# Folded triangle brought to its chunks by TensorE products instead of transfers and a partition shuffle, in a recommendation tower kernel

## The chip, the cores and the metric

The kernel runs on one core of a Trainium2 chip. The metric is the device time of one execution in microseconds (us). Matrix products run on TensorE (PE, its weight loads are PEld), which writes PSUM only; VectorE (DVE), ScalarE (ACT) and GpSimd (POOL) do the rest, and the SyncE queue (SPq) issues plain transfers. Every engine works through its own list in order and waits on semaphores, so an instruction that waits also holds back all that stands behind it.

## The reference

512 samples (B), 26 embedding tables, 32 interaction rows. Cut to what is computed:

```python
e = stack([tbl_f[ids[:, f]] for f in range(26)], axis=1)   # 512 x 26 x 64
x = layer_norm(dense_t @ Wd.T, gd, bd)                     # 512 x 128
y = layer_norm(einsum('bnd,ed->bne', e, Ws), gs, bs)
y = layer_norm(einsum('bne,pn->bep', y, Wsi), gsi, bsi)    # 32 rows of 128 per sample
T = concatenate([x[:, None, :], swapaxes(y, 1, 2)], axis=1)
Z = einsum('bnd,bmd->bnm', T, T)                           # 33 x 33 Gram matrix of each sample
out = layer_norm(Z[:, TRIL_I, TRIL_J] @ Wl.T, gl, bl)      # 528 entries below the diagonal
z = out * (arange(512) < 384)
h = maximum(concatenate([z, dense_t], axis=1) @ W_top1 + b_top1, 0.0)
h = maximum(h @ W_top2 + b_top2, 0.0)
y = h @ W_top3                                             # 512 x 1
```

The change concerns the step between `Z` and the product with `Wl`: the triangle's entries must lie along the 128 partitions before TensorE can contract over them.

## The kernel before, in words

The 512 samples are four groups (`g`, NG = 4) of 128. A group's 3328 embedding rows are 26 tiles of 128 rows, handled as 13 pairs; two pairs make a quad. A group is also four blocks (`m`) of 32 samples, and a block two halves.

- POOL issues one indirect gather per tile (104, line 376). Before every quad it waits until PE has transposed the quad three before it.
- Per quad: PE transposes the rows (`tu`, L416), ACT copies them (`embT`, L692), PE multiplies them for the row variances (`tu`, L424), DVE and ACT turn that into a scale, DVE scales the rows (`emb`, L972), and PE combines them with the weights of the interaction (`pc`, L441).
- Per block: ACT copies `pc` to `cs` (L702), PE projects it (`py`, L457 and L462), ACT squares, DVE sums and normalises it into `T` (L978, L987), and PE forms the Gram products of each pair of samples (`pz`, L477, eight products of 64 stationary columns and 67 moving ones per half block, put alternately into the PSUM partitions 0 to 63 and 64 to 127). ACT copies them to `gram` (L718), which has two buffers, one for even groups and one for odd.
- Per group: in `gram`, partition 32a + i holds row i of the Gram matrices of the 32 samples of set a (a = 0 to 3). The flat layer wants chunks: partition 32r + i, chunk k, holds the entries of column 4r + k. The 32 by 32 triangle is folded, so that only columns 0 to 15 are needed: where i is not below the diagonal, the entry is taken from row 31 - i and column 31 - c instead. `stack` on the SP queue does the move with 16 transfers (L353), the upright and the other half of the columns in one. Then `merge` on DVE turns the second half around within each 32 partitions (`stream_shuffle`, L997) and overwrites it under a mask with the first (L1000), into `zm`. `flat_layer` (L492, L496) is five products of 512 moving columns into the bank `pf`. Layer norm (L1012 to L1021), transposes (L502) and the three top layers (L509, L528, L542) follow in the same bank.
- For the last group nothing remains to hide a transfer: its stacking is 16 copies on POOL for the first half of the samples (L401), and then 16 copies spread over POOL, ACT and DVE (L404, L778, L1007).

What sets the order: each engine's list is written as a loop over ticks. A pair of tiles is four ticks, a group is 52, and `groups_at(tick, lag)` and its like say at which tick an operation of a group, block, quad or pair stands on that engine's list. The lists are not tied to each other, except by the semaphores. After the loop an explicit list ends the program; it contains the last two groups' flat layers. `merge` of the groups 0 to 2 is on DVE's list at lag 27, `flat_layer(g, 0)` on PE's at lag 34, for the groups 0 and 1; that of group 2 is the first entry of the list after the loop.

Of the kernel before, what the change touches and what calls it, by code (L numbers as in the profile page):

```python
# [7 lines left out]
ACT = mybir.ActivationFunctionType  # L8
# [5 lines left out]
P = 128  # L14
# [5 lines left out]
PR = 32  # L20
# [86 lines left out]

STACKING = 16 * 4 * 4

ACT_PARTS = [(1, 1), (1, 2), (1, 3), (3, 2), (3, 3)]  # L110
POOL_PARTS = [(2, 0), (2, 1), (2, 2), (2, 3)]
DVE_PARTS = [(a, r) for a in range(4) for r in range(4) if (a, r) not in ACT_PARTS + POOL_PARTS]

EARLY = NB // 2

# [9 lines left out]
def dlrm_tower(nc, t):  # L125
    ctx = ExitStack()
    with ctx:
# [29 lines left out]
        z = [sb(f"z{i}", [P, 2, 4, KC, NB]) for i in range(2)]  # L157
# [16 lines left out]
        wsT = proj_w[:, P:]  # L174
        wc = sb("wc", [P, P])
# [73 lines left out]
        z_done = sem("z_done")  # L249
        f_done = sem("f_done")  # L250
# [19 lines left out]
        gram_ready = sem("gram_ready")  # L270
        f_sd_ready = sem("f_sd_ready")
# [34 lines left out]
        stacked = [sem(f"stacked{i}") for i in range(2)]  # L306
        late_stacked = sem("late_stacked")
        linear_ready = sem("linear_ready")
        turned = sem("turned")
# [18 lines left out]
        def layer2(g, m):  # L328
            return PF[:, P * m:P * m + P] if g < NG - 1 else [PF, PZ][m][:, 0:P]
# [7 lines left out]
        def _(sp):  # L337
# [25 lines left out]
        def _(pool):  # L363
# [38 lines left out]
            pool.wait_ge(gram_ready, NG * QUARTERS)  # L402
            for a, r in POOL_PARTS:
                i = pool.tensor_copy(z[last % 2][PR * r:PR * r + PR, :, a, :, EARLY:], folded(last, a, r, slice(EARLY, NB)))  # L404
            i.then_inc(late_stacked, 1)

        @block.tensor
        def _(pe):
# [71 lines left out]

            def flat_layer(g, k):
                if k == 0:

                    pe.wait_ge(merged, g + 1)
                    pe.wait_ge(zx_xs_ready, g + 1)
                    if g < NG - 1:
                        wait_if_any(pe, y_ready, g)
# [106 lines left out]
            for tick in range(END):  # L594
                for g in groups_at(tick, 59, NG - 2):
                    mlp1(g, 1)
                for m in blocks_at(tick, 16):
                    gram_products(m, 0)
                for g in groups_at(tick, 41, NG - 2):
# [3 lines left out]
                for g in groups_at(tick, 75, NG - 2):  # L603
                    mlp2(g)
                for i in quads_at(tick, -8):
                    spread_products(i)
                if tick == 4:
                    x_sums()
                for m in blocks_at(tick, 4):
                    project(m)  # L610
                for step in pairs_at(tick, 1):
                    combine(step)
                for m in blocks_at(tick, 19):
                    gram_products(m, 1)
                for g in groups_at(tick, 68, NG - 2):
                    mlp1(g, 3)
                for g in groups_at(tick, 41, NG - 2):
                    flat_layer(g, 2)
                for g in groups_at(tick, 46, NG - 2):
                    flat_layer(g, 3)  # L620
                for g in groups_at(tick, 53, NG - 2):
                    z_transposes(g)
                if tick == 19:
                    folded_weights()
                for g in groups_at(tick, 66, NG - 2):
                    mlp1(g, 2)
                for g in groups_at(tick, 47, NG - 2):
                    flat_layer(g, 4)
                for i in quads_at(tick, -13):
                    transposes(i)  # L630
                for g in groups_at(tick, 80, NG - 2):
                    mlp3(g)
                for g in groups_at(tick, 58, NG - 2):
                    mlp1(g, 0)
# [3 lines left out]
            flat_layer(last - 1, 0)  # L638
            combine(STEPS - 4)
            spread_products(QUADS - 1)  # L640
            combine(STEPS - 3)
            flat_layer(last - 1, 1)
            project(end - 1)
            flat_layer(last - 1, 2)
            flat_layer(last - 1, 3)
            combine(STEPS - 2)
            combine(STEPS - 1)
            gram_products(end - 2, 0)
# [3 lines left out]
            gram_products(end - 1, 0)  # L652
            mlp1_dense(last, 0)
            z_transposes(last - 1)
            gram_products(end - 1, 1)
            mlp1(last - 1, 0)
            gram_products(end, 0)
            mlp1_dense(last, 1)
            gram_products(end, 1)
            mlp1(last - 1, 1)  # L660
            mlp1(last - 1, 2)
            mlp1_dense(last, 2)
            mlp1(last - 1, 3)
            for k in range(5):
                flat_layer(last, k)
            mlp1_dense(last, 3)
            mlp2(last - 1)
            z_transposes(last)
            mlp3(last - 1)
            for k in range(4):  # L670
                mlp1_rest(last, k)
# [4 lines left out]
        def _(act):  # L676
# [97 lines left out]
            def late_stack(g, samples):  # L774

                act.wait_ge(gram_ready, QUARTERS * (g + 1))
                for a, r in ACT_PARTS:
                    i = act.activation(z[g % 2][PR * r:PR * r + PR, :, a, :, samples], folded(g, a, r, samples), ACT.Copy)  # L778
                i.then_inc(late_stacked, 1)
# [385 lines left out]
```

## Time and profile before

| | |
|---|---|
| median of 3 runs | 200.68 us (197.92 to 201.56) |
| the profiled execution | 199.84 us, span 198.0 us |
| what lies around the span | 1.84 us |
| mean granted TensorE clock | 0.94 |
| PE idle in the span | about 39 us |

The span goes from the first to the last instruction of the profile; the 1.84 us around it is start and end of the execution. The page's second part cuts the span into 40 slices of 4.95 us and gives each engine's busy share in tenths:

```profile
PE   0556587998497694899999948999999299989984
POOL 1877877777777777777777761567700000361000
PEclk9999999999969978589999996999999859999999
```

PE is nearly full from slice 16 (80 us) on, except for slices 23 and 31 and the last one. The row PEclk is the clock that the throttle granted.

### The profile page before, as it was taken

How to read it: one execution, taken by the hardware profiler on the slowest of the kernel's cores; microseconds unless marked ns; L12 is line 12 of the kernel's file. 1: busy time of each engine (PE TensorE's matmuls, PEld its weight loads, DVE VectorE, ACT ScalarE, POOL GpSimd, SP SyncE). 2: the span in 40 equal slices, each digit the busy share in tenths (PEclk: the TensorE clock that was granted, in tenths of full speed). 3: DMA queues.
4: the chain of work that ended last, by engine and by line, in shares of the span. 5: the costliest groups of instructions: out<-in, count | busy, mean ns of one | idle time of the engine just before them, and what ended most of it. 6: DMA issues, size and time to landing. Idle time of an engine off the chain costs nothing.

```text
span 198.0 us, 3366 instructions
## 1 busy us (share of the span) xinstructions
PE 158.7 (80%) x1221; PEld 108.5 (55%) x1221; DVE 120.2 (61%) x326; ACT 77.1 (39%) x222; POOL 108.7 (55%) x139
## 2 busy tenths in 40 slices
PE   0556587998497694899999948999999299989984
PEld 0544443465256352556696726569886164677673
DVE  1652749678919772957854829679473675838300
ACT  3032024255435522253725423346465032654062
POOL 1877877777777777777777761567700000361000
PEclk9999999999969978589999996999999859999999
DMA  5499111111111232111112320111122000000000
GB/s 179 137 304 364 26 27 26 22 31 27 28 30 27 53 79 58 27 27 27 31 24 55 71 60 7 30 19 25 29 51 53 13 3 0 2 3 0 0 3 0
DMA packets 9730, 9.78 MB, mean 49 GB/s; under 512 B 3665, under 2 KB 7377, under 8 KB 9458
## 3 DMA queue, kind: packets, MB, share of 16 engines
q0 software_dynamic: 3328, 3.41, 9.9%
q1 hardware_dynamic: 5954, 5.18, 8.4%
q10 hardware_dynamic: 432, 0.97, 1.5%
q8 instruction: 10, 0.16, 0.4%
q14 instruction: 6, 0.05, 0.1%
HBM read 7.98 MB, written 0.00 MB: 40 GB/s over the span
## 4 chain that ended last, share of the span: by engine, by line
PE 42%; POOL 19%; SPq 14%; issue 8%; DMA 6%; DVE 6%; ACT 5%; ACTq 0%
POOL emb L376 18%; SPq L353 14%; PE pf L492 6%; PE pf L509 6%; PE pz L477 6%; PE pc L441 5%; PE tu L424 4%; PE py L462 3%; DMA z<-gram 3%; PE py L492 2%; DMA index_parts<-index_parts_dram 2%; ACT zT L743 2%; PE tu L416 2%; PE pf L496 1%; DMA emb<-tables_dram,rows_at 1%
## 5 line engine op out<-in xcount | busy, mean ns | idle before, releaser
L376 POOL DMA_INDIRECT emb<-tables_dram,rows_at x104 | 100.6, 967 | 37.4 <-issue 30.7
L441 PE MATMUL pc<-wbd,emb 128*128 128x192 f32 (+4 forms) x128 | 30.4, 340 | 3.6 <-DVE emb L972 3.6
L441 PEld LDWEIGHTS pc<-wbd,emb 128*128 128x128 f32 x128 | 21.1, 214 | 16.2 <-issue 9.2
L978 DVE TENSOR_REDUCE y_ms<-ysq 128x16 f32<-128x512 f32 x32 | 20.4, 680 | 14.5 <-ACT ysq L707 14.5
L424 PE MATMUL tu<-mbd,embT 128*128 128x128 f32 x104 | 20.0, 320 | 6.5 <-ACT embT L692 6.1
L477 PE MATMUL pz<-T 128*64 128x67 f32 x512 | 23.0, 234 | 1.6 <-DVE T L987 1.5
L707 ACT ACTIVATE ysq<-py 128x512 f32<-128x512 f32 x32 | 17.4, 595 | 17.6 <-PE py L462 17.5
L477 PEld LDWEIGHTS pz<-T 128*64 128x64 f32 x512 | 18.5, 141 | 9.7 <-issue 5.9
L424 PEld LDWEIGHTS tu<-mbd,embT 128*128 128x128 f32 x104 | 15.4, 211 | 11.7 <-ACT embT L692 10.4
L492 PE MATMUL pf<-wl,zm 128*128 128x512 f32 x24 | 16.2, 769 | 6.7 <-ACT y_row L762 3.8
L987 DVE TENSOR_TENSOR T<-py,y_r 128x512 f32<-128x512 f32 x32 | 20.6, 688 | 0.6
L401 POOL COPY z<-gram 32x128 f32<-32x128 f32 x16 | 4.6, 289 | 27.7 <-ACT gram L718 27.1
L958 DVE TENSOR_TENSOR prod<-tu,emb 128x256 f32<-128x256 f32 x26 | 10.9, 419 | 14.3 <-PE tu L424 14.1
L462 PE MATMUL py<-cs,wg 64*128 64x512 f32 x64 | 18.1, 648 | 0.0
L416 PE MATMUL tu<-proj_w,emb 128*128 128x128 f32 x52 | 12.6, 314 | 5.8 <-DMA emb<-tables_dram,rows_at 5.8
L718 ACT ACTIVATE gram<-pz 128x268 f32<-128x268 f32 x32 | 12.5, 390 | 9.4 <-PE pz L477 9.2
L697 ACT ACTIVATE u_sd<-u_ms 128x4 f32<-128x4 f32 x26 | 5.4, 207 | 27.2 <-DVE u_ms L964 27.2
L702 ACT ACTIVATE cs<-pc 128x512 f32<-128x512 f32 x16 | 9.5, 596 | 13.9 <-PE pc L441 13.9
L416 PEld LDWEIGHTS tu<-proj_w,emb 128*128 128x128 f32 x52 | 7.4, 160 | 10.2 <-DMA emb<-tables_dram,rows_at 7.0
L692 ACT ACTIVATE embT<-tu 128x256 f32<-128x256 f32 x26 | 9.8, 377 | 6.3 <-PE tu L416 6.3
L972 DVE TENSOR_TENSOR emb<-emb,u_r 128x256 f32<-128x256 f32 x26 | 11.1, 425 | 0.9
L961 DVE TENSOR_REDUCE u_sum<-prod 128x4 f32<-128x256 f32 x26 | 10.9, 420 | 0.9
(140 smaller groups left out, 208.0 us busy)
## 6 DMA issues: line engine op xcount, KB each, us to landing
emb<-tables_dram,rows_at POOLq DMA_INDIRECT x104, 2.5
z<-gram SPq DMA_DIRECT2D x48, 32.0 KB
w<-w_dram SPq DMA_DIRECT2D x1, 1280.0 KB, 6.1
wl<-wl_dram SPq DMA_DIRECT2D x1, 1024.0 KB, 5.1
denseT<-denseT_dram ACTq DMA_DIRECT2D x1, 512.0 KB, 5.1
w<-w_dram SPq DMA_DIRECT2D x1, 512.0 KB, 6.6
comb_w<-comb_w_dram ACTq DMA_DIRECT2D x1, 311.0 KB, 3.3
sel<-sel_dram SPq DMA_DIRECT2D x1, 240.0 KB, 5.2
```

The lines of the kernel that those rows point to most:

```text
L353: sp.dma_start(z[g % 2][PR * r:PR * r + PR, :, a, :, samples], folded(g, a, r, samples)).then_inc(stacked[g % 2], 16)
L376: pool.indirect_dma_start(emb[:, 2 * pair + half, :], None, t["tables"], bass.IndirectOffsetOnAxis(ap=rows_at[:, 2 * g + half, j:j + 1], a ...
L416: mm = pe.transpose(TU[i % NTU][:, P * half:P * half + P], emb[:, 4 * i + 2 * half:4 * i + 2 * half + 2, :].rearrange("p t d -> p (t d)"), ...
L424: mm = pe.matmul(TU[i % NTU][:, QUAD + P * half:QUAD + P * half + P], embT[:, i % 2, P * half:P * half + P], mbd[:, :], start=True, stop=True)
L441: mm = pe.matmul(PC[m % NPC][:, :, :].rearrange("p b c -> p (b c)")[:, col:col + n], of, wbd[:, :, :].rearrange("p b c -> p (b c)")[:, at: ...
L462: mm = pe.matmul(PY[half][:, :, :].rearrange("p b c -> p (b c)"), wg[at, :], cs[at, m % 2, :, :].rearrange("p b c -> p (b c)"), start=Fals ...
L477: mm = pe.matmul(PZ[2 * PR * h:2 * PR * h + 2 * PR, ITEMS * b:ITEMS * (b + 1)], of[:, 0:2 * PR], of, start=True, stop=True)
L492: pe.matmul(f_bank(g)[:, :], zm[g % 2][:, k, :, :].rearrange("p a b -> p (a b)"), wl[:, k, :], start=(k == 0), stop=False)
L707: act.activation(ysq[:, half, :, :], PY[half][:, :, :], ACT.Square, scale=float(PR) ** -0.5).then_inc(ysq_ready, 1)
L718: act.activation(gram[:, g % 2, :, SLOTS * q:SLOTS * (q + 1)], PZv, ACT.Copy).then_inc(gram_ready, 1)
L978: dve.tensor_reduce(y_ms[:, m % 2, half, :], ysq[:, half, :, :], AX_X, ALU.add).then_inc(y_ms_ready, 1)
L987: dve.tensor_tensor(to, PY[half][:, :, :].rearrange("p (b s) c -> p b s c", s=2), y_r[:, m % 2, half, :].rearrange("p (b s) -> p b s", s=2 ...
```

## The change

The transfers of `stack`, the copies on POOL, ACT and DVE for the last group, and the shuffle are taken out, with the tensor `z`. In their place PE forms, per group, two sets of 16 small products, each with 32 stationary columns and 128 moving ones. The stationary operand is 32 columns of an identity: the product picks the 32 rows of a set `a` out of `gram` and puts them on the PSUM partitions 32r to 32r + 31. `turned_chunks` uses an identity whose columns are reversed within each 32 (`turning`, made once on DVE), which does what the shuffle did; ACT copies its bank to `zm` with the chunks' order reversed (`turned_copy`). `upright_chunks` then writes the same bank `pf` (for the last group another one), and DVE merges it from PSUM under the mask. Every lag of the ticks and the list after the loop are new; the loop's lists have a page of such numbers, of which two lines stand here.

```diff
-        z = [sb(f"z{i}", [P, 2, 4, KC, NB]) for i in range(2)]
+        turning = sb("turning", [P, 4, PR])
...
         def f_bank(g):
-            return PF if g < NG - 1 else PY[0][:, :, :].rearrange("p b c -> p (b c)")
-
-        def folded(g, a, r, columns):
-
-            at = PR * (a % 2) + KC * r
-            of = gram[PR * a:PR * a + PR, g % 2, at:at + KC, columns]
-            row, k, column = of.ap
-            return bass.AP(of.tensor, of.offset, [row, (NB * (PR - KC - 2 * KC * r), 2), k, column])
+            return PF if g < NG - 1 else PZ
+
+        def chunk_bank(g, upright):
+            bank = PF[:, :] if g < NG - 1 else PY[int(upright)][:, :, :].rearrange("p b c -> p (b c)")
+            return bank.rearrange("p (k a b) -> p k a b", a=4, b=NB)
+
+        def columns(g, a, r, upright):
+
+            at = PR * (a % 2) + (KC * r if upright else PR - KC - KC * r)
+            return gram[:, g % 2, at:at + KC, :].rearrange("p k b -> p (k b)")
...
-            def stack(g, samples):
-
-                sp.wait_ge(gram_ready, g * QUARTERS + samples.stop // SLOTS)
-                wait_if_any(sp, f_done, g - 1)
-                for a in range(4):
-                    for r in range(4):
-                        sp.dma_start(z[g % 2][PR * r:PR * r + PR, :, a, :, samples], folded(g, a, r, samples)).then_inc(stacked[g % 2], 16)
-
-            for g in range(NG - 1):
-                stack(g, slice(0, NB))
...
-            last = NG - 1
-            pool.wait_ge(gram_ready, NG * QUARTERS - QUARTERS // 2)
-            pool.wait_ge(f_done, last - 1)
-            for a in range(4):
-                for r in range(4):
-                    pool.tensor_copy(z[last % 2][PR * r:PR * r + PR, :, a, :, 0:EARLY], folded(last, a, r, slice(0, EARLY)))
...
+            def turned_chunks(g):
+
+                pe.wait_ge(gram_ready, (g + 1) * QUARTERS)
+                if g < NG - 1:
+                    wait_if_any(pe, y_ready, g)
+                if g == 0:
+                    pe.wait_ge(turning_ready, 1)
+                for a in range(4):
+                    for r in range(4):
+                        mm = pe.matmul(chunk_bank(g, False)[PR * r:PR * r + PR, :, a, :], turning[:, a, :],
+                                       columns(g, a, r, False), start=True, stop=True)
+                mm.then_inc(turned_done, 1)
+
+            def upright_chunks(g):
+
+                if g < NG - 1:
+                    pe.wait_ge(turned_ready, g + 1)
+                for a in range(4):
+                    for r in range(4):
+                        mm = pe.matmul(chunk_bank(g, True)[PR * r:PR * r + PR, :, a, :], ident[:, PR * a:PR * a + PR],
+                                       columns(g, a, r, True), start=True, stop=True)
+                mm.then_inc(upright_done, 1)
...
-                for g in groups_at(tick, 34, NG - 2):
-                    flat_layer(g, 0)
...
+                for g in groups_at(tick, 44, NG - 2):
+                    flat_layer(g, 0)
...
             def gram_copy(m, half):
                 g, q = m // BLOCKS, 2 * (m % BLOCKS) + half
                 act.wait_ge(z_done, 2 * m + half + 1)
-                wait_if_any(act, stacked[g % 2], STACKING * (g // 2))
+                wait_if_any(act, upright_done, g - 1)
+                wait_if_any(act, linear_ready, g - 1)
...
+            def turned_copy(g):
+
+                act.wait_ge(turned_done, g + 1)
+                act.activation(zm[g % 2][:, ::-1, :, :], chunk_bank(g, False), ACT.Copy).then_inc(turned_ready, 1)
...
+            def turn_identity():
+                dve.tensor_copy(turning[:, :, :], ident.rearrange("p (a i) -> p a i", a=4)[:, :, ::-1]).then_inc(turning_ready, 1)
...
             def merge(g):
 
-                if g < NG - 1:
-                    dve.wait_ge(stacked[g % 2], STACKING * (g // 2 + 1))
-                else:
-                    dve.wait_ge(late_stacked, 3)
-                dve.stream_shuffle(zm[g % 2][:, ::-1, :, :].rearrange("p k a b -> p a k b"), z[g % 2][:, 1, :, :, :],
-                                   [PR - 1 - i for i in range(PR)]).then_inc(turned, 1)
-                dve.wait_ge(turned, g + 1)
+                dve.wait_ge(turned_ready, g + 1)
+                dve.wait_ge(upright_done, g + 1)
                 dve.copy_predicated(zm[g % 2][:, :, :, :], mask[:, :].unsqueeze(2).unsqueeze(3).to_broadcast([P, KC, 4, NB]),
-                                    z[g % 2][:, 0, :, :, :].rearrange("p a k b -> p k a b")).then_inc(merged, 1)
+                                    chunk_bank(g, True)).then_inc(merged, 1)
```

PE's list around the end of the gathers, before. `tu` on `gathered50` and `gathered51` is the transposition of the last quad, and `pf<-wl,zm0` the first product of group 2's flat layer (line numbers are those of the kernel before).

```order
L477 MATMUL pz<-T 64x67 x7
L416 MATMUL tu1<-proj_w,emb 128x128 [waits multiplied,gathered50]
L416 MATMUL tu1<-proj_w,emb 128x128 [waits gathered51]
L441 MATMUL pc0<-wbd,emb 128x192 [waits scaled]
L492 MATMUL pf<-wl,zm0 128x512 [waits y_ready,zx_xs_ready,merged]
L441 MATMUL pc0<-wbd,emb 128x128 [waits scaled]
L441 MATMUL pc1<-wbd,emb 128x64 [waits cs_ready]
L424 MATMUL tu1<-mbd,embT 128x128 [waits embT_ready]
```

The same place on PE in the changed kernel (line numbers are its own: L462 is `turned_chunks`, L472 `upright_chunks`, L485 `flat_layer`).

```order
L449 MATMUL pz<-T 64x67 x7
L413 MATMUL pc0<-wbd,emb 128x192 [waits scaled]
L462 MATMUL pf<-gram,turning 32x4x32 [waits y_ready,gram_ready]
L462 MATMUL pf<-gram,turning 32x4x32 x15
L413 MATMUL pc0<-wbd,emb 128x128 [waits scaled]
L413 MATMUL pc1<-wbd,emb 128x64 [waits cs_ready]
L396 MATMUL tu1<-mbd,embT 128x128 [waits embT_ready]
L396 MATMUL tu1<-mbd,embT 128x128
L413 MATMUL pc1<-wbd,emb 128x192 [waits scaled]
L472 MATMUL pf<-gram,proj_w 32x4x32 [waits turned_ready]
L472 MATMUL pf<-gram,proj_w 32x4x32 x15
L429 MATMUL py0<-bias_r,bias_l 128x512 [waits T_ready,cs_ready]
```

The flat layer's wait on `merged` has gone from this place to behind the next projection; where it was, PE now waits on `gram_ready`, five products later on `turned_ready`. The last group, before and after, on the same engine. Before:

```order
L477 MATMUL pz<-T 64x67 x7
L509 MATMUL pf<-denseT,w1 128x128 [waits zT_ready]
L509 MATMUL pf<-denseT,w1 128x128
L509 MATMUL pf<-zT,w1 128x128 x3
L509 MATMUL pf<-denseT,w1 128x128 [waits zT_ready]
L509 MATMUL pf<-denseT,w1 128x128
L509 MATMUL pf<-zT,w1 128x128 x3
L514 MATMUL pc0<-denseT,w1 128x128 x2
L509 MATMUL pf<-denseT,w1 128x128 [waits zT_ready]
L509 MATMUL pf<-denseT,w1 128x128
L509 MATMUL pf<-zT,w1 128x128 x3
L492 MATMUL py0<-wl,zm1 128x512 [waits zx_xs_ready,merged]
```

Of the change:

```order
L449 MATMUL pz<-T 64x67 x7
L502 MATMUL pf<-denseT,w1 128x128 [waits zT_ready]
L502 MATMUL pf<-denseT,w1 128x128
L502 MATMUL pf<-zT,w1 128x128 x3
L462 MATMUL py0<-gram,turning 32x4x32 [waits gram_ready]
L462 MATMUL py0<-gram,turning 32x4x32 x15
L472 MATMUL py1<-gram,proj_w 32x4x32 x16
L502 MATMUL pf<-denseT,w1 128x128 [waits zT_ready]
L502 MATMUL pf<-denseT,w1 128x128
L502 MATMUL pf<-zT,w1 128x128 x3
L485 MATMUL pz<-wl,zm1 128x512 [waits zx_xs_ready,merged]
```

One of the three parts of the first top layer that stood between the last Gram products and the flat layer has moved ahead of them, and the two sets of 16 products stand in its place.

## Rows read from the trace of the kernel before

**Rows 1.** The page's first part: busy time, share of the span and instructions.
```profile
PE 158.7 (80%) x1221; PEld 108.5 (55%) x1221; DVE 120.2 (61%) x326; ACT 77.1 (39%) x222; POOL 108.7 (55%) x139
```
**Rows 2.** The chain that ended last, group 1's stacking: start us, us, what.
```profile
104.42 0.40 ACT gram L718
104.84 0.58 SPq L353
...
114.37 0.60 SPq L353
115.01 2.35 DMA z<-gram
117.40 0.72 DVE zm L997 x2
118.14 0.73 DVE zm L1000
118.96 0.44 DVE emb L972
```
**Rows 3.** Waits of DVE: who waited for whom, us, times, longest.
```profile
DVE zm L997 <- DMA z<-gram: 13.2, 3, 4.6
```
**Rows 4.** Timeline of PE: start us, us, instructions, [idle before, releaser].
```profile
79.37 2.07 PE L492 MATMUL pf<-wl,zm 128*128 128x512 f32 x2 [2.92 <-DVE zm L1000]
...
119.44 0.97 PE L441 MATMUL pc<-wbd,emb 128*128 128x192 f32 x2 [3.46 <-DVE emb L972]
...
153.58 0.44 PE L416 MATMUL tu<-proj_w,emb 128*128 128x128 f32 x2
...
158.12 2.04 PE L492 MATMUL pf<-wl,zm 128*128 128x512 f32 x2 [3.77 <-ACT y_row L762]
```
**Rows 5.** Stretches behind those waits: us, busy per engine, granted clock, DMA share, GB/s.
```profile
79.37:85.38 6.01, 5.32 (x28) 3.41 (x28) 5.69 (x17) 1.88 (x6) 4.67 (x5) 0.50 0.16 27
119.44:122.92 3.48, 3.48 (x10) 2.34 (x10) 3.38 (x8) 0.81 (x3) 0.10 (x1) 0.51 0.00 0
158.12:163.89 5.77, 5.77 (x14) 3.44 (x14) 4.31 (x12) 1.68 (x5) 0.00 (x0) 0.50 0.01 3
```
**Rows 6.** The chain again, prices of PE's products at full clock.
```profile
63.91 0.62 PE pz L477 x16
...
88.99 0.62 PE pz L477 x16
...
102.64 1.12 PE pf L509 x10
```
**Rows 7.** Groups of instructions by line: xcount, busy us, mean ns, idle before.
```profile
L718 ACT ACTIVATE gram<-pz 128x268 f32<-128x268 f32 x32 | 12.5, 390 | 9.4 <-PE pz L477 9.2
L702 ACT ACTIVATE cs<-pc 128x512 f32<-128x512 f32 x16 | 9.5, 596 | 13.9 <-PE pc L441 13.9
L1000 DVE COPY_PREDICATED zm<-mask,z 128x512 f32<-128x512 int32 x4 | 2.9, 730 | 0.1
```
**Rows 8.** The gathers' line: durations ns, first and last start us; POOL's waits there.
```profile
L376 POOL DMA_INDIRECT emb<-tables_dram,rows_at x104: 943/947/1534, 5.0 to 143.1; - x104
...
  PE tu L416: 6.5, 2
...
DMA to landing us min/median/max: 2.4/2.5/6.0
```
**Rows 9.** Timeline of the end, DVE and PE.
```profile
177.93 1.90 DVE L1007 COPY z<-gram 32x128 f32<-32x128 f32 x7 [1.88 <-ACT gram L718]
...
180.66 0.73 DVE L1000 COPY_PREDICATED zm<-mask,z 128x512 f32<-128x512 int32 x1
...
181.45 3.70 PE L492 MATMUL py<-wl,zm 128*128 128x512 f32 x8
```

More of the change, by code:

```diff
@@ L594, in _ @@
             for tick in range(END):
-                for g in groups_at(tick, 59, NG - 2):
-                    mlp1(g, 1)
+                if tick == 5:
+                    x_sums()
+                for m in blocks_at(tick, 5):
+                    project(m)
+                for g in groups_at(tick, 52, NG - 2):
+                    flat_layer(g, 4)
+                for g in groups_at(tick, 69, NG - 2):
+                    mlp1(g, 3)
+                for g in groups_at(tick, 51, NG - 2):
+                    flat_layer(g, 3)
@@ new lines, in _ @@
+                for g in groups_at(tick, 84, NG - 2):
+                    mlp3(g)
+                for g in groups_at(tick, 59, NG - 2):
+                    z_transposes(g)
+                for step in pairs_at(tick, 1):
+                    combine(step)
+                for g in groups_at(tick, 65, NG - 2):
+                    mlp1(g, 0)
+                for g in groups_at(tick, 50, NG - 2):
+                    flat_layer(g, 2)
+                for g in groups_at(tick, 37, NG - 2):
+                    upright_chunks(g)
@@ L619, in _ @@
[L619 to L629, printed above, removed]
+                for g in groups_at(tick, 32, NG - 2):
+                    turned_chunks(g)
@@ L633, in _ @@
-                for g in groups_at(tick, 58, NG - 2):
-                    mlp1(g, 0)
+                for g in groups_at(tick, 64, NG - 2):
+                    mlp1(g, 1)
             last = NG - 1
             end = BLOCKS * NG - 1
-            flat_layer(last - 1, 0)
+            turned_chunks(last - 1)
             combine(STEPS - 4)
@@ L641, in _ @@
             combine(STEPS - 3)
+            upright_chunks(last - 1)
+            project(end - 1)
+            flat_layer(last - 1, 0)
+            gram_products(end - 2, 0)
+            combine(STEPS - 2)
+            combine(STEPS - 1)
             flat_layer(last - 1, 1)
-            project(end - 1)
             flat_layer(last - 1, 2)
             flat_layer(last - 1, 3)
-            combine(STEPS - 2)
-            combine(STEPS - 1)
-            gram_products(end - 2, 0)
             flat_layer(last - 1, 4)
@@ L652, in _ @@
             gram_products(end - 1, 0)
+            z_transposes(last - 1)
+            mlp1_dense(last, 2)
             mlp1_dense(last, 0)
-            z_transposes(last - 1)
             gram_products(end - 1, 1)
+            mlp1_dense(last, 3)
+            mlp1(last - 1, 3)
+            gram_products(end, 0)
+            mlp1(last - 1, 1)
+            gram_products(end, 1)
             mlp1(last - 1, 0)
[L657 to L660, printed above, removed]
+            turned_chunks(last)
+            upright_chunks(last)
             mlp1(last - 1, 2)
[L662 to L666, printed above, removed]
+            flat_layer(last, 0)
+            flat_layer(last, 1)
+            flat_layer(last, 2)
+            flat_layer(last, 3)
+            flat_layer(last, 4)
             mlp2(last - 1)
             z_transposes(last)
+            mlp1_dense(last, 1)
             mlp3(last - 1)
-            for k in range(4):
-                mlp1_rest(last, k)
+            mlp1_rest(last, 0)
+            mlp1_rest(last, 1)
+            mlp1_rest(last, 2)
+            mlp1_rest(last, 3)
             mlp2(last)
@@ L842, in _ @@
             y_square(end - 1)
-            y_spread(end - 1)
             gram_copy(end - 2, 0)
             c_copy(end)
+            y_spread(end - 1)
+            x_sums_copy(last)
+            gram_copy(end - 2, 1)
             f_spread(last - 1)
-            gram_copy(end - 2, 1)
             y_square(end)
@@ L1073, in _ @@
-                for g in groups_at(tick, 21, NG - 1):
-                    linear_features(g, 0)
+                if tick == 42:
+                    turn_identity()
+                for g in groups_at(tick, 15, NG - 1):
+                    linear_features(g, 0)
+                for m in blocks_at(tick, 5):
+                    y_sums(m)
+                for g in groups_at(tick, 36, NG - 2):
+                    merge(g)
+                for i in quads_at(tick, -8):
+                    scale_rows(i)
@@ new lines, in _ @@
+                for m in blocks_at(tick, 6):
+                    normalise(m)
+                for i in quads_at(tick, -11):
+                    u_sums(i)
+                for g in groups_at(tick, 48, NG - 2):
+                    z_stats(g)
+                if tick == 1:
+                    fold_weights()
+                for g in groups_at(tick, 26, NG - 1):
+                    linear_features(g, 2)
+                for g in groups_at(tick, 35, NG - 1):
+                    linear_features(g, 3)
@@ L1076, in _ @@
+                for g in groups_at(tick, 23, NG - 1):
+                    linear_features(g, 1)
+                for g in groups_at(tick, 51, NG - 2):
+                    z_normalised(g)
+                for k in pairs_at(tick, 24, KC):
+                    scale_wl(k)
             last = NG - 1
             end = BLOCKS * NG - 1
-            u_sums(QUADS - 1)
+            merge(last - 1)
+            linear_features(last - 1, 3)
             scale_rows(QUADS - 1)
-            linear_features(last - 1, 3)
@@ L1086, in _ @@
             normalise(end)
-            late_stack(last, slice(EARLY, NB))
+            linear_features(last, 0)
+            linear_features(last, 1)
+            linear_features(last, 2)
             merge(last)
-            for k in range(4):
-                linear_features(last, k)
+            linear_features(last, 3)
             z_stats(last)
```

128 lines of the change are left out of this document (40 added, 88 removed).

## The prediction

> **What bounds the kernel now.** I read the page's busy shares first, then the chain that ended last, then the waits, and last the timeline of PE around each wait. PE is the busiest engine, 80% of the span [rows 1], and nobody else is near it, so the question is what PE waits for in the other fifth, and at which clock it works.
>
> The chain shows the stacking of group 1 [rows 2]. The last Gram copy ends at 104.8 us. Then the SP queue issues 16 transfers one after the other, about 0.6 us each with one longer, until 115.0 us; the last lands at 117.4 us, and shuffle and merge take DVE until 118.9 us. So 14 us lie between a finished Gram matrix and a merged one. The list gives it fewer. DVE comes to the shuffle early and stands there three times, 13.2 us in all [rows 3], and everything behind the shuffle stands with it. PE then stops, once for the merged chunks themselves, once for scaled rows that stood on DVE's list behind the merge, and once for a row of `y_row`, which in the last case is only ACT's entry behind one that waited for DVE [rows 4]. The reader is to see that the three named releasers (zm, emb, y_row) are one cause.
>
> The three stops are 2.92 + 3.46 + 3.77 = 10.15 us [rows 4]. Behind each of them PE works at a granted clock of 0.50 to 0.51, which is 1.2 GHz where it has 2.4 otherwise [rows 5]; ahead of each it had stood still for about 3 us or more.
>
> The gathers are the other candidate. The last starts at 143.1 us and POOL stood 6.5 us for PE's transposes [rows 8], so without PE's delays the last one could be out at about 137.5 us and landed by 140. PE transposes that last quad at 153.58 us [rows 4]. PE is about 13 us behind the gathers there, so the gathers don't bound the end.
>
> **What is removed.** The three stops, 10.15 us. The stacking's 14 us is replaced by: 16 products, a copy on ACT like that of `cs` (0.60), 16 products, a merge (0.73) [rows 7], some 4 us, and the new lists give it more than that: `turned_chunks` of groups 0 and 1 stands 16 ticks behind the last Gram products of the group, four pairs of gathers.
>
> The slow clock behind the stops: PE was busy 5.32 + 3.48 + 5.77 = 14.57 us at half clock [rows 5]. At full clock that is half, 7.3 us less. I take all of it. The bound below is nothing, if other waits keep the clock down.
>
> The shuffles (0.7 us each on DVE), the 48 transfers, and the copies of the last group on POOL, ACT and DVE. DVE is at 61% [rows 1], and the shuffles are hidden once DVE no longer stands. The SP queue has nothing left behind the transfers but the store of the output. In the last group DVE's copies (1.90), shuffle and merge ended at 181.4 us, and PE began the flat layer at 181.45, straight from other products [rows 9]: this chain was covered by first-layer products, so its removal gives nothing of itself.
>
> **What is added.** Eight sets of 16 products on PE, the disputed price; call one set T. All of it is on the path, because PE is what sets the end. The nearest row is the Gram set: eight products of 64 stationary and 67 moving columns in 0.62 us [rows 6], 78 ns each, 1.16 ns per moving column. First-layer products, 128 by 128, are five in 1.12 us: 224 ns each, 1.75 ns per moving column. So the Gram products, which go to two halves of the columns in turn, do overlap. If they overlap fully in twos, eight of them are 8 x 67 x 0.875 = 0.47 us, and 0.15 us remain for going into and out of this form. The new products go to four quarters in turn:
>
> - four at a time: 16 x 128 x 1.75 / 4 = 0.90, with 0.15 for the change of form T = 1.05;
> - two at a time: 1.79 + 0.15 = 1.94;
> - one at a time: 16 x 0.224 = 3.6, with the change of form a little more.
>
> I take 1.05, since the Gram row lies so near to what full overlap gives, and set the ends at 0.9 and 3.6. Eight sets: 8.4 us (7.2 to 28.8).
>
> The Trainium skill, in "TensorE: Matmul & The Clock Gate", section "Part 3: Packing small matmuls — row/col tiling", says that three products of 32 stationary columns side by side ran 2.38 times as fast as in turn. An estimate from that page at this factor is T = 1.5, and 3.7 us more than my sum; it is a rival below. The Trainium skill, in "TensorEngine Tiling (Array Packing)", section "Key Properties", speaks against the change: going from one way of dividing the array to another drains it. The trace agrees as far as the Gram sets' remainder of 0.15 us goes, which is in T above.
>
> A wait for the last Gram copy in group 2: between the Gram products and `turned_chunks` stands one product of `pc` only, some 0.33 us by 1.75 ns a column, against a copy of 0.39 [rows 7] and the two handovers. I take 0.3 us. In the last group 1.12 us of first-layer products stand there, and that is enough.
>
> The waits of the new steps on one another: `upright_chunks` waits for ACT's copy (0.60). Between stand five products of 640 columns together, about 1.1 us. `flat_layer` waits for the merge (0.73), and behind `upright_chunks` stands a projection. In the last group `turned_chunks` is covered for ACT by `upright_chunks` itself (1.05), and the merge by 1.12 us of the first layer. I cost these at nothing; without the cover it is 0.60 + 0.73 and three handovers, about 1.6 us a group.
>
> On the other engines: ACT gets four copies of 0.6 us and is at 39%. DVE gets one small copy for `turning`. `folded_weights` and `fold_weights` change their places in the first 45 us, where PE still waits for gathers; nothing.
>
> **The sum**, against the profiled execution's own span: 198.0 - 10.15 - 7.3 + 8.4 + 0.3 = 189.3 us. With the 1.84 us around the span, 191 us. That is 4.4% under the profiled execution's 199.84 and 4.8% under the median of 200.68. A check on the gathers: PE would come to the last quad at 153.6 - 6.4 (two stops) - 4.4 (their slow clock) + 4.2 (four sets) = 147 us, still 7 us behind the landed gathers. PE stays the bound.
>
> **The rivals.**
>
> - *Partly four at a time* (T halfway between 1.05 and 1.94, 1.5). For it: even the Gram row doesn't reach twice the rate of the large products. 3.6 us more, 195 us. This is also what the factor of 2.38 in the Trainium skill's "TensorE: Matmul & The Clock Gate" would give.
> - *Two at a time* (T = 1.94). For it: the only row with side-by-side products shows two. Then 7.1 us more, 198 us, no change.
> - *One at a time* (T = 3.6), the case on the other side. The mechanism is that four quarters can't be fed at once from the same 128 partitions of `gram`, and the sets then cost 28.8 us on the bounding engine. That gives 189.3 + 20.4 = 209.7 in span, 211.5 us. It decides from T = 2.15 on, where eight sets cost the 17.3 us that the stops and the clock give. Against it speaks that the Gram products cost two thirds per column of the large ones.
> - *The chain of four steps is exposed.* PE to ACT to PE to DVE to PE, 1.6 us in each group, and the clock falls again behind one of them: 6.4 + 1, 198 us. For it: the bank `pf` is now taken from `turned_chunks` to the last top layer, 52 ticks out of 52, so that each group's first set also waits for the group before. Against it: the products that stand between, above.
> - *More than forecast.* The new lists put transposes three ticks earlier, and small waits of PE for `embT` and `T` (some 2 us behind 80 us) go too; 187 us.
> - That the change doesn't do what it says can be ruled out; no transfer of `gram` is left on any list.
>
> **Chances.** Forecast 0.50; partly four at a time 0.12; two at a time 0.12; one at a time 0.08; exposed chain 0.10; more than forecast 0.08. A measurement of this kernel tells a difference of about 2% from none, which is under 196.7 or over 204.7 us. Faster takes the forecast, the better case, nearly all of the partly overlapped one, and a third of the two middle ones, which lie 1 us above the bound: 0.50 + 0.08 + 0.10 + 0.06 = 0.74. Same: 0.17. Slower: 0.09. The range reaches from the better case to a little past the two middle ones, 186 to 200 us, and leaves out the serial case and a little on each side.
>
> **What would show it.** Right: a set of 16 products (32 records) takes 1.0 to 1.1 us of PE; no wait of PE above 1 us behind 80 us; granted clock 1.0 in all stretches behind 85 us; DVE's wait ahead of the merge under 1 us each; the last quad's transposes at 145 to 149 us; PE's busy time lower than 158.7 in spite of the new products. Wrong: sets of 1.9 us or more; a stop of PE ahead of `upright_chunks` or of the flat layer with ACT's copy or the merge as releaser; a clock of 0.5 behind it; POOL standing less but PE no earlier.

## The result

| | before | changed |
|---|---|---|
| median of 10 runs each, same chip | 198.62 us (196.54 to 201.56) | 188.49 us (187.51 to 189.71) |
| profiled execution / its span | 199.84 / 198.0 us | 188.63 / 186.8 us |
| PE busy | 158.7 us | 158.3 us |

The ratio is 0.9526, 95% interval 0.9489 to 0.9564: faster. Ratios here and below compare only those runs of a kernel that lie within 1.5% of its fastest, so they are not the quotients of the medians shown. The forecast was 191.0 us, in a range of 186 to 200.

The page of the changed kernel: the busy shares, which answer to [rows 1], then PE and its granted clock in 40 slices (4.67 us each).

```profile
PE 158.3 (85%) x1477; PEld 113.0 (60%) x1477; DVE 116.5 (62%) x312; ACT 78.1 (42%) x221; POOL 101.8 (54%) x119
...
PE   0283693999859974999989999999999999999994
...
PEclk9997569699996999799999999999999999999999
```

From 80 us on (slice 17, counted from 0), PE is full but for one slice at eight tenths and the end, and the clock is whole. The next two rows cut both kernels at 76 us, just ahead of group 0's first step behind the Gram products: the stretch and its length, then busy time (and records) of PE, PEld, DVE, ACT and POOL, PE's granted clock, the DMA share and GB/s. First the kernel before:

```profile
76.00:198.00 122.00, 106.02 (x864) 75.06 (x862) 72.53 (x191) 50.00 (x146) 53.07 (x70) 0.93 0.12 24
```

The changed kernel:

```profile
76.00:186.80 110.80, 106.48 (x1134) 78.52 (x1126) 67.12 (x171) 51.14 (x144) 46.09 (x49) 0.99 0.09 16
```

PE's idle time there fell from 122.0 - 106.0 = 16.0 us to 110.8 - 106.5 = 4.3 us. Its busy time rose by 0.5 us: the half clock behind the three stops had cost 7.3 us [rows 5], and the eight sets of products take about as much. All of the 11.2 us in span is therefore idle time.

The timeline of PE in the changed kernel around group 2 (start us, us, what) shows the new steps; L462 is `turned_chunks`, L472 `upright_chunks`, L485 `flat_layer`:

```profile
142.96 0.44 PE L388 MATMUL tu<-proj_w,emb 128*128 128x128 f32 x2
...
146.70 1.08 PE L462 MATMUL pf<-gram,turning 128*32 128x128 f32 x32
147.71 0.66 PE L413 MATMUL pc<-wbd,emb 128*128 128x128 f32 x4
...
149.12 1.08 PE L472 MATMUL pf<-gram,proj_w 128*32 128x128 f32 x32
150.14 0.39 PE L429 MATMUL py<-bias_r,bias_l 64*128 64x512 bf16 x2
...
151.31 1.13 PE L485 MATMUL pf<-wl,zm 128*128 128x512 f32 x2
```

No bracket with an idle time stands in any of these rows, where [rows 4] had 3.77 us at the flat layer. From the start of a set to the start of the next instruction is 147.71 - 146.70 = 1.01 us. Group 0's first set, the only one at half clock, took 1.86.

### The profile page after: what moved, and what is told of

It is laid out like the page before. It is cut to its first block, busy times and chain, and to the rows that moved or that the text cites. A ratio compares the mean times of both kernels' runs of the same rounds, so it can differ in the third digit from the quotient of the medians.

```text
span 186.8 us, 3800 instructions
## 1 busy us (share of the span) xinstructions
PE 158.3 (85%) x1477; PEld 113.0 (60%) x1477; DVE 116.5 (62%) x312; ACT 78.1 (42%) x221; POOL 101.8 (54%) x119
## 4 chain that ended last, share of the span: by engine, by line
PE 52%; POOL 27%; issue 9%; DVE 6%; DMA 3%; ACT 2%; ACTq 0%
POOL emb L359 26%; PE pf L502 8%; PE pz L449 7%; PE pc L413 6%; PE pf L485 6%; PE py L434 5%; PE tu L396 3%; PE pf L462 2%; PE pf L521 2%; PE pz L485 2%; PE tu L388 2%; PE py L429 2%; DMA index_parts<-index_parts_dram 2%; PE pf L472 2%; PE pf L489 1%
## 5 line engine op out<-in xcount | busy, mean ns | idle before, releaser
L359 POOL DMA_INDIRECT emb<-tables_dram,rows_at x104 | 99.5, 957 | 31.6 <-issue 30.4
L413 PE MATMUL pc<-wbd,emb 128*128 128x192 f32 (+4 forms) x128 | 28.7, 336 | 0.0
L413 PEld LDWEIGHTS pc<-wbd,emb 128*128 128x128 f32 x128 | 19.9, 202 | 12.8 <-issue 6.6
L449 PEld LDWEIGHTS pz<-T 128*64 128x64 f32 x512 | 18.0, 138 | 13.1 <-issue 6.2
L449 PE MATMUL pz<-T 128*64 128x67 f32 x512 | 22.5, 230 | 3.4 <-DVE T L998 3.4
L396 PE MATMUL tu<-mbd,embT 128*128 128x128 f32 x104 | 18.3, 303 | 2.3 <-ACT embT L698 2.2
L396 PEld LDWEIGHTS tu<-mbd,embT 128*128 128x128 f32 x104 | 16.0, 211 | 4.5 <-ACT embT L698 3.5
L388 PEld LDWEIGHTS tu<-proj_w,emb 128*128 128x128 f32 x52 | 6.7, 151 | 10.1 <-DMA emb<-tables_dram,rows_at 9.2
L485 PE MATMUL pf<-wl,zm 128*128 128x512 f32 x24 | 11.4, 597 | 0.0
L703 ACT ACTIVATE u_sd<-u_ms 128x4 f32<-128x4 f32 x26 | 5.3, 204 | 11.6 <-DVE u_ms L975 11.2
L993 DVE RECIPROCAL y_r<-y_sd 128x32 f32<-128x32 f32 x16 | 5.6, 350 | 7.1 <-ACT y_sd L718 7.1
```

What stands on the lines that cost most here:

```text
L359: pool.indirect_dma_start(emb[:, 2 * pair + half, :], None, t["tables"], bass.IndirectOffsetOnAxis(ap=rows_at[:, 2 * g + half, j:j + 1], a ...
L388: mm = pe.transpose(TU[i % NTU][:, P * half:P * half + P], emb[:, 4 * i + 2 * half:4 * i + 2 * half + 2, :].rearrange("p t d -> p (t d)"), ...
L396: mm = pe.matmul(TU[i % NTU][:, QUAD + P * half:QUAD + P * half + P], embT[:, i % 2, P * half:P * half + P], mbd[:, :], start=True, stop=True)
L413: mm = pe.matmul(PC[m % NPC][:, :, :].rearrange("p b c -> p (b c)")[:, col:col + n], of, wbd[:, :, :].rearrange("p b c -> p (b c)")[:, at: ...
L449: mm = pe.matmul(PZ[2 * PR * h:2 * PR * h + 2 * PR, ITEMS * b:ITEMS * (b + 1)], of[:, 0:2 * PR], of, start=True, stop=True)
L485: pe.matmul(f_bank(g)[:, :], zm[g % 2][:, k, :, :].rearrange("p a b -> p (a b)"), wl[:, k, :], start=(k == 0), stop=False)
```

## The experiments

Nine more kernels were timed, and then the changed kernel and one of the nine again in more rounds. The question after the result was which part of the change had given the gain: it does two things at once, another way of moving the triangle, and new places for nearly every step on every list.

### The move and the lists, apart

**The new lists with the old transfers.** The changed kernel gets `stack`, the copies of the last group and the shuffle back; all its lags stay.

```diff
-                for g in groups_at(tick, 37, NG - 2):
-                    upright_chunks(g)
-                for g in groups_at(tick, 32, NG - 2):
-                    turned_chunks(g)
...
+            for g in range(3):
+                stack(g, slice(0, NB))
```

> The lists and lags of the changed kernel, but the move is the old one: 16 transfers a group with shuffle and merge for groups 0 to 2, copies on three engines for the last. Theory (the transfers themselves are the wait): the stops of groups 0 and 1 may go, since merge and flat layer stand later, but group 2's chain of 14 us from the Gram copy to the merge lies open on TensorE: a stop of some 9 us ahead of its first flat-layer product and half clock behind it, about 194 us. Rival (it was only the orders): 189 us or less, since TensorE has 8 us less work than in the changed kernel.

Measured: 186.02 us, ratio 0.9373 (0.9312 to 0.9434). My theory fell here. The transfers are as slow as they were, and yet the kernel is not slower than the changed one. DVE in this kernel, group 2:

```profile
148.07 0.17 DVE L1014 TENSOR_SCALAR u_ms<-u_sum 128x4 f32<-128x4 f32 x1
...
148.15 0.71 DVE L1048 STREAM_SHUFFLE zm<-z 128x512 f32<-128x512 f32 x1
148.90 0.73 DVE L1051 COPY_PREDICATED zm<-mask,z 128x512 f32<-128x512 int32 x1
```

DVE comes to the shuffle from its other work and waits for nothing: the transfers of this group were issued from 135.0 to 146.3 us. In writing the expectation I had put the group's last Gram products right ahead of its flat layer; they stand at 133.9 us, some 14 us ahead of the merge's place. What PE waits for there, and in the last group:

```profile
147.39 0.39 PE L470 MATMUL py<-bias_r,bias_l 64*128 64x512 bf16 x2 [0.76 <-DVE T L1037]
...
149.69 1.12 PE L528 MATMUL pf<-wl,zm 128*128 128x512 f32 x2 [1.04 <-DVE zm L1051]
...
168.35 3.70 PE L528 MATMUL pz<-wl,zm 128*128 128x512 f32 x8 [1.54 <-DVE zm L1051]
```

The last is the largest of PE's waits behind 80 us, and the clock behind all of them is 1.00.

**The new move on the old lists.** The other steps keep the places of the kernel before. The steps of the move need some: `turned_chunks` at lag 31, `upright_chunks` at 34, the merge at 33 and the flat layer's first product at 36.

```diff
-                for g in groups_at(tick, 44, NG - 2):
+                for g in groups_at(tick, 36, NG - 2):
                     flat_layer(g, 0)
```

> The lists of the kernel before, with the new move put in at the nearest place (turned at lag 31, upright at 34, the merge at 33, the first flat-layer product at 36; the end likewise). Theory (removing the transfers gives it): 190 to 192 us, with none of the three stops. Rival (the orders give it): 196 us or more.

Measured: 189.23 us, ratio 0.9563 (0.9507 to 0.9619), within 1 us of the changed kernel. So the products remove the stops close to the old places, as the new lists remove them with the transfers. This kernel is not the move alone, though: its merge stands six ticks later than before, its first flat-layer product two, and group 2's flat layer behind the next projection. With transfers and the merge just as late, PE still stops for 2.4 us and more at each flat layer (below), and two ticks are 1.4 us, so by this estimate those places alone would leave about 1 to 2 us of each stop. That was not timed. Here PE does wait for merges, 1.5 us in all; the longest of these waits is in group 0:

```profile
76.16 1.13 PE L485 MATMUL pf<-wl,zm 128*128 128x512 f32 x2 [0.91 <-DVE zm L1001]
```

**Transfers for groups 0 and 1, products for 2 and 3.**

```diff
-            for g in range(3):
+            for g in range(2):
                 stack(g, slice(0, NB))
...
+            turned_chunks(last - 1)
+            upright_chunks(last - 1)
+            turned_chunks(last)
+            upright_chunks(last)
```

> The changed kernel, but groups 0 and 1 by transfers, shuffle and merge; groups 2 and 3 by products. The lists leave the transfers of groups 0 and 1 some 14 us. Theory (TensorE bounds from 75 us on, and a transfer that nobody waits for costs nothing): four sets of 1.0 us and the half-clock one less, about 184 us. Rival (the transfers block VectorE again, or the gathers bound): 188 us or more.

Measured: 186.27 us, ratio 0.9389 (0.9341 to 0.9438). Four sets less on PE gave 2.2 us against the changed kernel, not 4. The number lies between the two that were expected. The gathers do not explain the missing 1.8 us: PE waited 8.1 us for them here against 7.8 in the changed kernel, in neither of them behind 76 us. Its waits for merges are 0.9 us in all; where the rest went is not shown.

**The last group by copies, as before.** The changed kernel with the 16 copies on POOL and the 16 on three engines for the last group alone.

```diff
-            turned_chunks(last)
-            upright_chunks(last)
+            late_stack(last, slice(EARLY, NB))
```

> The changed kernel, but the last group's chunks by copies on GpSimd, ScalarE and VectorE with shuffle and merge, as before; 1.1 us of first-layer products fewer stand over it than before. Theory (as predicted, the last group's chain was covered and its removal gives nothing by itself): 188 to 189 us. Rival (the end of the last group is where time was gained): 190 us or more.

Measured: 187.94 us, ratio 0.9487 (0.944 to 0.9535). As expected: in the last group, where the copies ran beside first-layer products [rows 9], the products gain nothing clear of the noise. PE does two sets less here and waits 1.5 us for the last merge.

### Is it the place on the lists alone?

Two kernels make single edits to the kernel *before*, whose transfers, shuffle and copies all stay. Between them they part the two effects of a consumer that stands too early: what is behind it on its own engine waits with it (DVE), and PE waits for it.

**The merge six ticks later, nothing else.**

```diff
-                for g in groups_at(tick, 27, NG - 1):
+                for g in groups_at(tick, 33, NG - 1):
                     merge(g)
```

> The kernel before, with one number changed: the merge stands at lag 33 on VectorE's list and not at 27, the flat layer stays at 34. Theory (the stops came from the place of the merge and of the flat layer, too early for a chain of 14 us): the scaled rows no longer stand behind the shuffle, so the middle stop goes or shrinks, the flat layer's two remain: 193 to 196 us. Rival (all three stops are VectorE's blocking alone): 190 us or less. Second rival (the transfers themselves slow the engines): 198.5 us.

Measured: 194.98 us, ratio 0.9874 (0.9781 to 0.9967). DVE's waits for the transfers, and PE's three stops:

```profile
DVE zm L997 <- DMA z<-gram: 2.7, 2, 1.7
```

```profile
78.58 1.17 PE L492 MATMUL pf<-wl,zm 128*128 128x512 f32 x2 [3.15 <-DVE zm L1000]
...
116.09 1.13 PE L492 MATMUL pf<-wl,zm 128*128 128x512 f32 x2 [2.44 <-DVE zm L1000]
...
153.72 1.22 PE L492 MATMUL pf<-wl,zm 128*128 128x512 f32 x2 [3.39 <-DVE zm L1000]
```

DVE now stands 2.7 us instead of the 13.2 of [rows 3]. The stops with the releasers `emb` and `y_row` in [rows 4] are gone, and at each of the three flat layers the merge itself is the releaser. The gain is 4.0 us by the medians and 2.5 by the ratio, and its interval is not clear of 2%; what is left is the flat layer, which also stands too early.

**The flat layer later as well.** 52 ticks are 116.09 - 78.58 = 37.5 us in the rows above, 0.72 us a tick, so seven ticks are 5.0 us, more than the largest stop. So the flat layer goes from lag 34 to 41, the merge from 27 to 36, and in the list after the loop group 2's merge and flat layer move behind `u_sums(25)` and `project(end - 1)`.

```diff
-                for g in groups_at(tick, 27, NG - 1):
+                for g in groups_at(tick, 36, NG - 2):
                     merge(g)
...
-                for g in groups_at(tick, 34, NG - 2):
+                for g in groups_at(tick, 41, NG - 2):
                     flat_layer(g, 0)
```

> The kernel before, with the merge at lag 36 and the first flat-layer product at lag 41, and likewise at the end of the lists (the flat layer of group 2 starts behind the next projection). Nothing else is moved, and the transfers stay. Theory: none of the three stops and no half clock behind 80 us, 186 to 189 us. Rival (the rest of the new lists, transposes three ticks earlier and a deeper pipeline, gives the gain): 193 us or more.

Measured: 185.53 us, ratio 0.9348 (0.9268 to 0.9428): the lowest median of the study, with every transfer in place. Its page, and its row from 76 us on:

```profile
PE 150.3 (81%) x1221; PEld 104.5 (57%) x1221; DVE 120.2 (65%) x326; ACT 76.8 (42%) x222; POOL 107.9 (58%) x139
...
PEclk9996579999975999999999999999999999999999
```

```profile
76.00:184.70 108.70, 98.61 (x860) 70.96 (x860) 70.63 (x185) 49.38 (x145) 52.27 (x70) 1.00 0.12 27
```

PE is busy for 98.6 us there, which is the 106.0 of the kernel before less the 7.3 that the slow clock had cost. Behind 76 us these are its largest waits for a gather, for `T` and for a merge:

```profile
79.03 0.33 PE L416 MATMUL tu<-proj_w,emb 128*128 128x128 f32 x1 [1.34 <-DMA emb<-tables_dram,rows_at]
...
114.01 0.69 PE L477 MATMUL pz<-T 128*64 128x67 f32 x16 [1.82 <-DVE T L987]
...
150.20 3.70 PE L492 MATMUL pf<-wl,zm 128*128 128x512 f32 x8 [1.04 <-DVE zm L1000]
```

### The price of a set

Three kernels change the products alone; the lists stay those of the changed kernel. They ran on another chip, beside the kernel before at a median of 199.04 us there. In the first, `turned_chunks` forms its 16 products twice.

```diff
-                for a in range(4):
+                for a in (0, 1, 2, 3, 0, 1, 2, 3):
```

> The changed kernel with every turned set formed twice over (32 products in place of 16, the same result). Theory (TensorE is the bound from 75 us on, a set costs 1.0 us): 4 more sets, 4.0 us more, 192.5 us. Rival (something else bounds): less than 2 us more.

Measured: 192.70 us, ratio 0.9722 (0.9611 to 0.9834).

```profile
149.68 1.96 PE L462 MATMUL pf<-gram,turning 128*32 128x128 f32 x64
151.56 0.66 PE L413 MATMUL pc<-wbd,emb 128*128 128x128 f32 x4
```

32 products take 1.88 us, 16 take 1.01: 0.87 for each 16, and 0.14 once. Four times 0.87 is 3.5 us, and the time rose by 192.70 - 188.49 = 4.2: work added to PE in this kernel lengthens it by about as much.

In the second, the order of the same 16 products is changed, so that four neighbours write the same quarter of the partitions; in the third they alternate between two quarters.

```diff
-                for a in range(4):
-                    for r in range(4):
+                for r in range(4):
+                    for a in range(4):
```

> The changed kernel with the loops over set and quarter exchanged, so that four products in a row go to the same quarter of the columns. Theory (a set is cheap because neighbours go to different quarters): a set takes up to 3.6 us, 2.0 to 2.6 us more for each of eight, 204 to 209 us. Rival (a product with 32 stationary columns is cheap as such, or the engine reorders them): 188.5 us as before.

Measured: 197.88 us, ratio 0.9987 (0.9941 to 1.0032).

```profile
152.73 2.46 PE L462 MATMUL pf<-gram,turning 128*32 128x128 f32 x32
155.12 0.66 PE L413 MATMUL pc<-wbd,emb 128*128 128x128 f32 x4
```

```diff
-                for a in range(4):
-                    for r in range(4):
+                for a, r0 in [(a, r0) for r0 in (0, 2) for a in range(4)]:
+                    for r in (r0, r0 + 1):
```

> The changed kernel with products that alternate between two quarters only, then between the other two. Theory: 1.9 us a set by the sum of the prediction's second case, 7 us more, 195.5 us. Rival (no dependence on the order): 188.5 us.

Measured: 191.01 us, ratio 0.9661 (0.9578 to 0.9745).

```profile
147.25 1.54 PE L462 MATMUL pf<-gram,turning 128*32 128x128 f32 x32
148.72 0.66 PE L413 MATMUL pc<-wbd,emb 128*128 128x128 f32 x4
```

A set takes 1.01 us with four quarters in turn, 1.47 with two and 2.39 with one. The mere order of two loops is worth 9.4 us by the medians, nearly all that the changed kernel gained.

The orders differ in a second thing: `a` chooses the stationary columns, and it changes 4 times in a set of the changed kernel, 8 and 16 times in these two. The three times would fit a price of (2.39 - 1.01) / 12 = 0.115 us for each change just as well. Against that stand the Gram products: each has stationary columns of its own, and eight take 0.62 us [rows 6], 0.078 each.

I had expected 1.94 and 3.6: both prices came from the product with 128 stationary columns, 0.224 us. With 32 columns, products that hardly overlap take (2.39 - 0.14) / 16 = 0.14 us each, where three of the fifteen handovers still change the quarter; with two quarters the next product to the same one comes after (1.47 - 0.14) / 8 = 0.17. One alone was not timed. The Trainium skill's "TensorE: Matmul & The Clock Gate", section "Part 3: Packing small matmuls — row/col tiling", has 2.38 as the gain of three products of 32 columns side by side, with 512 moving columns each. These rows give 2.39 / 1.01 = 2.4 for four with 128 moving columns, so they agree in size, not like for like; what was wrong in my use of it was the base to which I applied it (0.224 us).

### The last comparison again

The difference between the changed kernel and its lists with transfers is near the noise of three rounds, so both were timed in five rounds on one chip, beside the two edits of the kernel before (three rounds each).

> The changed kernel itself, beside the next one on the same chip: 188.5 us.

> The kernel with the new lists and the old move again: 186.0 us, so 2.5 us under the changed kernel. If chips or sessions differ, the difference shrinks to less than 1 us.

| all on one chip | median us | ratio to before (95%) |
|---|---|---|
| changed kernel | 188.56 | 0.9503 (0.9446 to 0.956) |
| its lists, with transfers | 186.42 | 0.9411 (0.9345 to 0.9477) |
| kernel before, merge and flat layer later | 185.53 | 0.9348 (0.9268 to 0.9428) |

The products cost 2.1 us net against the transfers on the same lists. That is much less than the 8 us of the eight sets, and the rest can be seen in PE's waits from 76 us on. The changed kernel waits there for no gather and no merge, and its idle time is 4.3 us. Its lists with transfers, in the trace of the first timing, have these:

```profile
76.00:184.90 108.90, 99.25 (x880) 71.97 (x879) 71.96 (x186) 51.34 (x147) 53.27 (x70) 1.00 0.12 27
```

```profile
PE tu L429 <- DMA emb<-tables_dram,rows_at: 2.4, 3, 1.2
PE pz L528 <- DVE zm L1051: 1.5, 1, 1.5
PE pf L528 <- DVE zm L1051: 1.0, 1, 1.0
```

PE is idle for 108.9 - 99.25 = 9.6 us, 5.3 more than in the changed kernel, and 2.4 + 1.5 + 1.0 = 4.9 of that are waits for gathers and merges. The second timing shows the same: 1.5 us for gathers and 3.3 for merges, of 5.7 us more idle time. With less to do, PE comes earlier to rows and chunks that are not there yet. Over the whole span the waits for gathers show nothing of this: they are 7.8 and 7.6 us in the two traces of the changed kernel, 11.8 and 7.2 with the transfers, most of it ahead of 76 us.

## Why the prediction was right, and where it was not

- **The stops and the half clock** (10.15 and 7.3 us): right in size. All three are gone, the clock is whole behind 80 us, and the kernel with only merge and flat layer moved has just the 98.6 us of PE work that is left when 7.3 is taken off. That the three named releasers were one cause is shown by two kernels: with the merge alone moved, two of the three changed to `zm`, and with the flat layer moved as well all three stops are gone.
- **What removes them**: this step failed. The prediction had the 14 us between Gram copy and merge as the thing to shorten, and took the move off the queue to be what shortens it. It mentioned that "the list gives it fewer", and that the new lists give it more, and did not ask whether the second alone would do. It does: 186.4 us on the new lists with transfers, 185.5 with only merge and flat layer later. The sum counts what the stops cost, whichever cure takes them away, and the changed kernel contains both; that the time came out in spite of this step was in part luck. The new move close to the old places also gives 189.2.
- **T, the price of a set**: right, 1.05 against 1.01, in the two parts of which it was made (0.90 and 0.15 against 0.87 and 0.14). The way to the first part was not: it took a quarter of 0.224 us for each product, while products that hardly overlap measured 0.14 to 0.17, so that the overlap gave a factor of about 3 at most and not 4. Two errors cancel there. The Trainium skill's rule in "TensorEngine Tiling (Array Packing)", section "Key Properties", that a new division of the array drains it, would stand behind the second part; it is 0.14 us a set here and decides nothing.
- **The rivals' prices** were too high: two at a time 1.47 and not 1.94, one at a time 2.39 and not 3.6. The case on the other side, slower than before, was not to be had from this mechanism: at one quarter at a time the kernel is at 197.9 us, no change, where 211.5 was worked out.
- **The exposed chain of four steps** did not appear. DVE waited 0.4 us once in the first three groups for `upright_chunks`, and 1.8 us in the last, where I had written under 1 us each. The flat layer behind it had no stop, so the miss cost nothing. Its row in the waits of the changed kernel:

```profile
DVE zm L1006 <- PE py L472: 1.8, 1, 1.8
```

- **The last quad** was transposed at 142.96 us and not between 145 and 149. The check left out that the new lists put these transposes three ticks earlier, though the rival "more than forecast" named it. With the products on the old lists they stand at 145.33 us, inside the window.
- **The gathers**: the last started at 135.8 us (forecast: out at about 137.5, where 143.1 - 6.5 is 136.6), and POOL waited 0.9 us for PE where it had waited 6.5 [rows 8].
- **The size**: the span was forecast at 189.3 us and came out at 186.8. From 76 us on, the sum had idle time falling by 9.85 us and busy time rising by 1.1; they changed by -11.7 and +0.5. So the difference is mostly small waits, the 2 us of "more than forecast", which went besides the stops. I had given that case 0.08 and should have put it into the sum: PE's idle time outside the stops was 16.0 - 10.15 = 5.9 us before and is 4.3 now.
- **PE's busy time** fell below 158.7 us as said, by 0.4 us.
- **DVE's wait ahead of the merge** was to stay under 1 us each and did not in the last group. It cost PE nothing, which began that flat layer without a wait:

```profile
DVE zm L1006 <- PE py L472: 1.8, 1, 1.8
```

What stays open: how the 3.0 us between the changed kernel and the fastest one divide between the products and the places of the other steps. The three kernels with transfers in at least two groups lie within 1 us of one another, and that is too near for these runs.

## What to carry to other kernels

When an engine stands for the end of a slow chain, first compare the chain's length with the distance that its consumer has on the in-order lists: moving the consumer later cost nothing here, took two lags and a few entries at the end of the lists, and showed that the faster chain was not needed. A move put on the bounding engine is paid for in that engine's time, here eight sets of 1.01 us, of which other waits absorbed about three quarters. And in what order small products write the quarters of the partitions is worth trying: alternating between the four gained 9.4 us here against one after the other.

## What the runs showed of the hardware

- Products of 32 stationary and 128 moving columns, fp32, 16 in a set: 1.01 us with neighbours on four different quarters, 1.47 on two, 2.39 on one. On one quarter that is 0.14 us a product, against 0.224 for one of 128 stationary and 128 moving columns, so fewer stationary columns were cheaper even with hardly any overlap.
- A doubled set took 1.88 us, so 0.14 us of a set is not in its products.
- 16 transfers within on-chip memory were issued in 10.2 to 11.3 us by one queue, before [rows 2] as on the new lists, and where the list gave them some 14 us PE's longest wait for their merge was 1.04 us.
